# A graph layer on one core: mixer work moved from VectorE to ScalarE, the mixer's finish moved from the gather to the tail, one gather product split through PSUM, and fewer empty instructions on GpSimd

### What is the reference?

```python
# message passing: gather the rows of dst, weight them, sum them by src
w = silu(silu(edge_attr @ fc_w1 / sqrt(8)) @ fc_w2 / 8) @ fc_w3 / 8
wA, wB, wC, wD = split(w, 4, axis=1)
es, ev = ys[dst], yv[dst]
m0a = wA * es * sh0
m0b = wD * einsum('eud,ed->eu', ev, sh1) * INV_SQRT3
m1a = wB[:, :, None] * es[:, :, None] * sh1[:, None, :]
m1b = wC[:, :, None] * ev * sh0[:, :, None]
ns, nv = segment_sum(concat(m0a, m0b), src), segment_sum(concat(m1a, m1b), src)
...
# mixer, per node: q, k, v of 16 groups x 32, scaled onto a ball
out = (v k^T) q / (sum(v) + ATT_EPS)             # relu on q and k
ft = logmap0(proj(expmap0(out))) @ w_res + b_res
fx = proj(expmap0(ft))                           # min(tanh(n), maxn) * ft / n
...
x = x + gnn(layernorm(x)) + mixer(layernorm(x))
x = x + experts(layernorm(x))
```

### What does the change do?

In the mixer, ScalarE makes `kr` (a relu) and `den` (a scale and a bias) where VectorE did. In the gather, the product with `y`'s first 64 columns, one instruction with 512 columns, becomes two of 256: one writes `scaled`, in PSUM, and the later product (`raised`) reads it there and not in SBUF. Of `finish` only the scale with the bias and the sum of squares stay beside the gather; the norm, the tanh and the factor are formed in the tail for all tiles at once, and a new operation `joined` for each tile adds the scaled mixer result to x, which the tail now loads itself. In the sort every second empty instruction goes, in the gather three of four.

```diff
             # sort, GpSimd
-                pool.nop(nofuse=True)
+                if slot % 2 == 0:
+                    pool.nop(nofuse=True)
                 pool.indirect_dma_start(e.sorted_d, bass.IndirectOffsetOnAxis(ap=idx[:, slot:slot + 1], axis=0),
...
             # mixer, VectorE
-                mark(dve.tensor_scalar(kr, qkv[:, :, 1], 0.0, None, ALU.max))
...
-                mark(dve.tensor_scalar(den, qkv[:, :, 2], kap, MIN_NORM, ALU.mult, ALU.add))
-                dve.wait_ge(mv, LINKS * t + 8)
-                dve.sem_inc(cat_used, 1)
...
-                if place in (15, 17, 19):
+                if place in (17, 19, 21):
...
-                if place == 21:
+                if place == 22:
                     attention(t)
...
             # mixer, ScalarE
+                if place == 10:
+                    free(act, mv, LINKS * (t - 1) + 2)
+                    act.activation(kr, qkv[:, :, 1], ACT.Relu).then_inc(mix_a, 1)
+                if place == 15:
+                    act.wait_ge(mv, LINKS * t + 6)
+                    act.activation(den, qkv[:, :, 2], ACT.Identity, scale=kap, bias=tiny).then_inc(mix_a, 1)
...
             # gather, GpSimd
+                pool.nop(nofuse=True)
                 for t in range(TP):
-                    pool.nop(nofuse=True)
                     pool.indirect_dma_start(y[k][:, t], None, e.y_d, bass.IndirectOffsetOnAxis(
...
             # gather, VectorE
-                dve.tensor_tensor(blocks(k)[:, :, 0::7],
-                                  y[k][:, :, 0:MUL].rearrange("p t (o u) -> p t o u", o=1).broadcast_to([P, TP, 2, MUL]),
-                                  pay[k][:, :, 0:2 * MUL].rearrange("p t (x u) -> p t x u", x=2),
-                                  ALU.mult).then_inc(prod, 1)
+                dve.tensor_tensor(scaled, y[k][:, :, 0:MUL], pay[k][:, :, MUL:2 * MUL], ALU.mult).then_inc(prod, 1)
+                dve.tensor_tensor(blocks(k)[:, :, 0], y[k][:, :, 0:MUL], pay[k][:, :, 0:MUL], ALU.mult
+                                  ).then_inc(prod, 1)
...
-                                  blocks(k)[:, :, 7:8].broadcast_to([P, TP, 3, MUL]),
+                                  scaled.rearrange("p t (o u) -> p t o u", o=1).broadcast_to([P, TP, 3, MUL]),
...
             # gather, finish on VectorE (g == 0 stays)
-                if g == 2:
-                    dve.wait_ge(fin_n, 2 * u + 1)
-                    dve.tensor_scalar(far, far, MIN_NORM, None, ALU.max).then_inc(fin, 1)
-                    dve.wait_ge(fin, FIN * u + 2)
-                    dve.reciprocal(near, far).then_inc(fin, 1)
-                if g == 4:
-                    dve.wait_ge(fin_n, 2 * u + 2)
-                    dve.tensor_scalar(bent, bent, MAXN, None, ALU.min).then_inc(fin, 1)
-                    dve.wait_ge(fin, FIN * u + 4)
-                    dve.tensor_tensor(near, near, bent, ALU.mult).then_inc(fin, 1)
-                    dve.wait_ge(fin, FIN * u + 5)
-                    dve.scalar_tensor_tensor(out=mix_t, in0=mix_t, scalar=near, in1=x_t, op0=ALU.mult, op1=ALU.add
-                                             ).then_inc(xm_rdy, 1)
...
             # gather, finish on ScalarE
-                    act.activation(junk, mix_t, ACT.Square, accum_out=near).then_inc(fin_s, 1)
-                    act.wait_ge(fin_s, u + 1)
-                    act.activation(far, near, ACT.Sqrt).then_inc(fin_n, 1)
-                if g == 3:
-                    act.wait_ge(fin, FIN * u + 2)
-                    act.activation(bent, far, ACT.Tanh).then_inc(fin_n, 1)
+                    act.wait_ge(ft, u + 1)
+                    free(act, ft_sq, u)
+                    act.activation(junk, mix_t, ACT.Square, accum_out=col(nf2, u)).then_inc(ft_sq, 1)
...
             # tail
-                sp.dma_start(raw(e, i), e.mix_d[i * P:(i + 1) * P, :]).then_inc(x_ld[i % NX], 16)
+                sp.dma_start(raw(e, i), io["x"][i * P:(i + 1) * P, :]).then_inc(x_ld[i % NX], 16)
+                sp.dma_start(mixed[:, i % NX], e.mix_d[i * P:(i + 1) * P, :]).then_inc(x_ld[i % NX], 16)
...
+            link(dve.tensor_scalar(nf2, nf2, MIN_NORM, None, ALU.max))
+            link(dve.reciprocal(dl, nf2))
+            dve.wait_ge(a, 3)
+            link(dve.tensor_scalar(th, th, MAXN, None, ALU.min))
+            link(dve.tensor_tensor(dl, dl, th, ALU.mult))
...
+            def joined(i):
+                dve.wait_ge(x_ld[i % NX], X0 + 32 * (i // NX + 1))
+                dve.scalar_tensor_tensor(out=raw(e, i), in0=mixed[:, i % NX], scalar=col(dl, i), in1=raw(e, i),
+                                         op0=ALU.mult, op1=ALU.add).then_inc(xm, 1)
...
-            tile_steps_unrolled((node, 2), (added, 5), (inverse, 4), (moments, 7), (stats, 6), (spread, 8), (normed, 9))
+            tile_steps_unrolled((node, 2), (added, 5), (joined, 4), (inverse, 4), (moments, 7), (stats, 6), (spread, 8), (normed, 9))
```

More of the change, by code:

```diff
@@ L377, in phase_sort @@
     o2 = st[:, 9]
+    tiny = mixr.take(1)
     S = e.sem
@@ L405, in phase_sort @@
     h_in, h_rdy, m_done, m_out, nrm = (S(n) for n in ("mix_in", "h_ready", "mix_product", "mix_copied", "mix_norm"))
-    m_sq, mv, cat_used, att_rdy, t_done, o2_rdy, aT, res, r_out, r_st = (S(n) for n in (
-        "mix_squares", "mix_vec", "cat_used", "att_ready", "att_transposed", "att_square", "attT_ready", "res_done",
+    m_sq, mv, mix_a, att_rdy, t_done, o2_rdy, aT, res, r_out, r_st = (S(n) for n in (
+        "mix_squares", "mix_vec", "mix_act", "att_ready", "att_transposed", "att_square", "attT_ready", "res_done",
         "res_copied", "res_stored"))
-    LINKS = 13
+    LINKS = 11
     TALLY = 44
@@ L710, in norm @@
                 if j == 6:
+                    dve.memset(tiny, MIN_NORM).then_inc(mw_rdy, 1)
                     dve.wait_ge(mw_ld, 16 * 3)
@@ L779, in factor @@
                 mark(dve.tensor_scalar(r2, r2, MIN_NORM, None, ALU.max))
+                dve.wait_ge(mv, LINKS * t + 3)
+                mark(dve.reciprocal(r2, r2))
                 dve.wait_ge(mv, LINKS * t + 4)
-                mark(dve.reciprocal(r2, r2))
+                mark(dve.tensor_scalar(r2, r2, ATANH_MAXN, 1.0, ALU.mult, ALU.min))
                 dve.wait_ge(mv, LINKS * t + 5)
-                mark(dve.tensor_scalar(r2, r2, ATANH_MAXN, 1.0, ALU.mult, ALU.min))
-                dve.wait_ge(mv, LINKS * t + 6)
                 mark(dve.tensor_tensor(kap, r2[:, 0:1], r2[:, 1:2], ALU.min))
-                dve.wait_ge(mv, LINKS * t + 7)
-                mark(dve.tensor_scalar(den, qkv[:, :, 2], kap, MIN_NORM, ALU.mult, ALU.add))
-                dve.wait_ge(mv, LINKS * t + 8)
-                dve.sem_inc(cat_used, 1)
             def attention(t):
-                dve.wait_ge(mv, LINKS * t + 11)
+                dve.wait_ge(mv, LINKS * t + 9)
                 mark(dve.scalar_tensor_tensor(out=qv, in0=qv, scalar=kap, in1=den, op0=ALU.mult, op1=ALU.mult))
                 mark(dve.tensor_scalar(ks, ks, kap, kap, ALU.mult, ALU.mult))
-                dve.wait_ge(mv, LINKS * t + 13)
+                dve.wait_ge(mv, LINKS * t + 11)
                 free(dve, t_done, t)
@@ L807, in mix @@
                 if place == 11:
-                    dve.wait_ge(mv, LINKS * t + 1)
+                    dve.wait_ge(mix_a, 2 * t + 1)
                     mark(dve.tensor_reduce(ks, kr, AX.X, ALU.add))
@@ L811, in mix @@
                     factor(t)
-                if place in (15, 17, 19):
-                    n = (place - 15) // 2
+                if place in (17, 19, 21):
+                    n = (place - 17) // 2
+                    dve.wait_ge(mix_a, 2 * t + 2)
                     part = den[:, (0, 6, 11)[n]:(6, 11, GROUPS)[n]]
                     mark(dve.reciprocal(part, part))
-                if place == 21:
+                if place == 22:
                     attention(t)
@@ L961, in mix @@
                     if n == 0:
-                        free(act, cat_used, t)
+                        free(act, mv, LINKS * (t - 1) + 1)
+                        free(act, mix_a, 2 * t)
                     act.activation(cat[:, at:at + w], bank[:, 0:w], ACT.Copy).then_inc(m_out, 1)
@@ L979, in mix @@
                     act.activation(attT.rearrange("p a b -> p (a b)"), wide[:, :], ACT.Copy).then_inc(aT, 1)
-                if place == 24:
+                if place == 25:
                     act.wait_ge(att_rdy, t + 1)
@@ L1121, in mix @@
                     if isinstance(t, int) and t == 0:
-                        pe.wait_ge(mw_rdy, NCH)
+                        pe.wait_ge(mw_rdy, NCH + 1)
                     pe.wait_ge(m_out, 4 * t + (place - 4))
@@ L1189, in phase_gather @@
     ends = [e.banks[TP + 1 + k % 2][:, :].rearrange("p (t c u) -> p t c u", t=TP, c=2) for k in range(TP)]
-    whole = e.banks[TP + 3][:, 0:TP * MUL].rearrange("p (t u) -> p t u", t=TP)
+    whole, scaled = (e.banks[TP + 3][:, h * TP * MUL:(h + 1) * TP * MUL].rearrange("p (t u) -> p t u", t=TP)
+                     for h in range(2))
```

(78 more changed lines are left out.)

### Where does the old version spend its time?

The page is one execution under the profiler, slowest core; times in us unless marked ns, Lnnn a source line. Parts: engine busy times, 40 slices in busy tenths (PEclk is TensorE's granted clock), DMA queues, the critical chain, the costliest instruction groups (busy, mean ns, idle before and its releaser), DMA issues. The chain is left out here.

```text
span 5000.7 us, 105247 instructions
## 1 busy us (share of the span) xinstructions
PE 4190.2 (84%) x16332; PEld 2299.5 (46%) x16333; DVE 3783.7 (76%) x8510; ACT 3314.5 (66%) x10451; POOL 3475.2 (69%) x3494
## 2 busy tenths in 40 slices
PE   4888989878888888758888888888888888888898
PEld 3666555566666666512222222222222222226566
DVE  8766666788889888858888788888887888878223
ACT  5454333377777777448878788788877888877221
POOL 4777777777777777767777777777777777762500
PEclk9999999999999999979999999999999999999999
DMA  4444444444444444357777777777777777763000
GB/s 135 138 155 155 153 150 149 139 137 134 133 134 134 133 134 133 116 158 206 208 206 206 204 205 203 203 210 207 207 205 204 207 207 203 208 170 109 30 17 26
DMA packets 511289, 796.29 MB, mean 159 GB/s; under 512 B 167271, under 2 KB 283879, under 8 KB 510956
## 3 DMA queue, kind: packets, MB, share of 16 engines
q1 hardware_dynamic: 351212, 351.88, 26.8%
q0 software_dynamic: 159744, 441.38, 25.8%
HBM read 524.47 MB, written 268.45 MB: 159 GB/s over the span
## 5 line engine op out<-in xcount | busy, mean ns | idle before, releaser
L1261 POOL DMA_INDIRECT region_c<-y_d,scratch x1712 | 1782.1, 1041 | 553.7 <-issue 416.9
L1431 PE MATMUL ring<-region_c,scratch 128*128 128x512 f32 x3424 | 1740.0, 631 | 364.4 <-DVE region_c L1328 363.8
L535 POOL DMA_INDIRECT sorted_d<-scratch x1616 | 1591.5, 985 | 549.6 <-issue 493.5
L1037 PE MATMUL ring<-scratch 128*128 128x256 f32 x3232 | 895.9, 401 | 249.8 <-DVE scratch L626 156.2
L1431 PEld LDWEIGHTS ring<-region_c,scratch 128*128 128x128 f32 x3424 | 591.8, 193 | 1009.6 <-issue 1009.6
L1370 ACT ACTIVATE bank<-region_c,scratch 128x64 f32<-128x64 f32 x3424 | 956.0, 302 | 23.3 <-DMA region_c<-y_d,scratch 23.0
L1037 PEld LDWEIGHTS ring<-scratch 128*128 128x128 f32 x3232 | 574.7, 192 | 518.7 <-DVE scratch L626 225.4
L1379 ACT ACTIVATE acc<-ring x857 | 503.5, 588 | 459.9 <-PE ring L1431 345.2
L1370 ACT ACTIVATE scratch<-region_c,scratch 128x64 f32<-128x64 f32 x1712 | 574.4, 336 | 5.8 <-issue 5.1
L1290 DVE TENSOR_TENSOR region_c<-region_c,scratch 128x512 f32<-128x512 f32 x428 | 296.4, 693 | 329.3 <-DMA region_c<-y_d,scratch 326.7
L1307 DVE TENSOR_TENSOR region_c<-region_c,scratch 128x768 f32<-128x768 f32 x428 | 420.0, 981 | 0.0
(11 more groups left out here) (306 smaller groups left out, 6385.8 us busy)
## 6 DMA issues: line engine op xcount, KB each, us to landing
scratch<-sorted_d SPq DMA_DIRECT2D x856, 262.0 KB, 3.5
region_c<-y_d,scratch POOLq DMA_INDIRECT x1712
sorted_d<-scratch POOLq DMA_INDIRECT x1616
region_c<-conv_d SPq DMA_DIRECT2D x49, 384.0 KB
conv_d<-acc SPq DMA_DIRECT2D x72, 256.0 KB, 2.4
scratch<-in_a_dram SPq DMA_DIRECT2D x101, 64.0 KB
y_d<-acc SPq DMA_DIRECT2D x49, 128.0 KB
sc_d<-acc SPq DMA_DIRECT2D x49, 128.0 KB
```

Of the source, the lines that this page charges most:

```text
L535: pool.indirect_dma_start(e.sorted_d, bass.IndirectOffsetOnAxis(ap=idx[:, slot:slot + 1], axis=0), rows[:, slot], None).then_inc(put[slot] ...
L1037: mm = pe.matmul(bank_w[s][:, k * D:(k + 1) * D], h2T[h][:, q * P:(q + 1) * P], w3z[:, k], start=True, stop=True)
L1261: pool.indirect_dma_start(y[k][:, t], None, e.y_d, bass.IndirectOffsetOnAxis(ap=pay[k][:, t, DST:DST + 1].bitcast(U32), axis=0)).then_inc( ...
L1431: mm = pe.matmul(e.ring[:, bass.ds(now, 512)], hot[k][:, t], msg[k][:, t], start=False, stop=(t % 2 == 1), skip_group_check=True)
```

### How long did it take before?

| | before |
|---|---|
| profiled execution | 5002.91 us, span 5000.7 us |
| granted TensorE clock, mean | 0.972 |
| TensorE, VectorE, ScalarE, GpSimd busy | 84%, 76%, 66%, 69% |
| sort, about 0 to 2150 us | 1616 scatters |
| gather, about 2150 to 4500 us | 1712 gathers |
| tail, about 4500 to 4640 us | 49 tiles |
| experts, to the end | 49 tiles |

### What was predicted before the run?

The prediction took both long stages, sort and gather, to go at GpSimd's pace. It summed 5014 - 63 (empty instructions) - 35 (stretched transfers) + 25 (tail) = 4941 us, range 4850 to 5030.

### Did it help?

The edit hardly moved the run time (-0.23%).

The kernel after takes 5003.81 us (median of 8 runs, 4998.51 to 5006.78) against 5013.18 us before (median of 8 runs). The ratio is 0.9977, with a 95% interval of 0.9967 to 0.9988: a gain of 0.1% to 0.3%, where 1.5% was forecast. The profiled executions don't show this gain: the one of before has a span of 5000.7 us and took 5002.91 us, less than any of its eight timed runs; the one of after has 5001.9 us. So differences of a few us between stages, read from one execution each, are not to be trusted.

A forecast was written before the change was run, and what follows sets the result against it.

The forecast's parts named there:

- The other way that the forecast named: Whole kernel: empty instructions were free, stretching stays, only the tail's 25 us is left, so about 5039 us.
- The empty instructions: Sort (808) and gather (1284): removing 2092 from GpSimd's 0.30 us gaps saves 0.03 us each, 63 us less.
- The stretched transfers: Sort and gather: less VectorE work beside GpSimd's transfers takes back a fifth of 179 us stretching, 35 us less.
- the 179 us: Stretching of GpSimd's transfers above 0.96 us: 139 us in the gather, 40 us in the sort.
- The tail: Tail: one more VectorE operation for each of 49 tiles, 23 us, and about 2 us for the new chain: 25 us more.
- Work moved between VectorE and ScalarE gains nothing by itself.: Both long stages: TensorE, VectorE and ScalarE, busy 0.85, 0.81 and 0.81, could follow a GpSimd up to a tenth faster.

### Why was the prediction wrong?

**The main cause: ScalarE's gather loop came to lie 8 instructions further on, and its stalls took back what the gather had gained.** The change made the kernel 0.23% faster, 9 us by the medians, where 73 us were forecast. Two steps of the forecast failed: 63 of the 73 us were for empty instructions that were never in the program, and the sum had no term for where ScalarE's gather loop lies. At an equal, nearly stall-free place of that loop the change is worth 49 us: with 60 instructions that wait for nothing put ahead of the loop in both kernels, the one before takes 4966.4 us and the changed one 4917.2 us. Without them the change moves the loop by 8 instructions, to where its stall at each of 47 returns is 5.0 us instead of 3.9 us (medians). The kernel before with nothing but such a move by 8 instructions takes 5040.0 us, 0.8% more than unmoved, and its gather 34 us more. In the changed kernel this cancels the gather's gain of 30 us (2310.0 to 2279.8 us with both loops moved by 60 instructions), and the gather measures +4 us, beside -22 us in the sort and +18 us in the tail. Against the changed kernel with its loop moved by 60 instructions, GpSimd was idle in the gather for 48 us more (601.8 and 553.6 us), and its transfers there took 25 us more (1738.4 and 1713.0 us).

The other way that the forecast named, 5039 us, had the empty instructions free and the transfers stretched as before. Its first half came true and its second did not. That the time stayed so near to the old one comes of effects that happen to cancel: shorter transfers in both long stages, against the loop's new place and the longer tail.

That the stall is the fetching of instructions is shown by the instruction queue. It moved 299 packets in the changed kernel and 75 with the loop moved by 60 instructions, while the idle time of about 5 us at ScalarE's return to a new round went away. Of the packets, 242 lie in the loop's 48 rounds in the changed kernel and 7 in the moved one. Why a move by 8 instructions makes the stall longer stays open: the kernel before has 297 packets with it and without it. The Trainium skill, "Runtime: NRT & Kernel Launch", section "Instruction fetch mechanics", says that most engines hold 32 KiB of instructions in 16 KiB blocks of 256, and that a branch to a block outside of that window waits for a fetch. Worked out from those figures, as an estimate, a loop of 298 instructions that touches two blocks stays held, and one that touches three is fetched anew each round. The trace agrees in that fetches in every round came and went with the place alone; their size fits roughly, about 5 packets of 8 KB a round where three blocks would be 6. That three blocks are touched at the old place is an inference from this; no run here shows the block borders themselves.

**The empty instructions: 63 us forecast, 0 found.** This step failed outright. The prediction took it as given that the 2092 empty instructions stood in the 0.30 us gaps and gave each 0.03 us. But those without a wait never get into the program, and the change removed only such ones: GpSimd has 447 instructions in the program before and after and executed 6639 in both traces, and the gap is 0.30 us in both.

**The stretched transfers: 35 us forecast, about 60 us found.** The forecast held that GpSimd's transfers take longer while VectorE works beside them, and gave the change a fifth of the 179 us. Its direction was right and its size too small. In the sort the scatters shrank by 21.4 us, and by 30 us with the mixer part alone (1591.5 to 1561.7 us); GpSimd's idle time stayed the same there (549.6 and 549.4 us), so all of it came off the stage. In the gather the split product with its read from PSUM was worth 37 us: with it undone and the loop moved by 60 instructions, the gather went from 2279.8 to 2316.5 us. Together it is about 60 us. The Trainium skill, "SBUF — State Buffer", section "SBUF: two separate sides", says that GpSimd and VectorE contend for one pair of SBUF ports, which a VectorE operation with two SBUF inputs holds while it runs, against a GpSimd operation that reads SBUF. The trace agrees so far as that the split, which leaves the later product one SBUF input, took 43 us off the transfers (1755.9 to 1713.0 us). No run here shows whether the operand in PSUM or the shorter instruction did it, or that the ports are the reason.

**The tail: 25 us forecast, 18 us found.** The forecast added one more operation of VectorE for each of 49 tiles at its full length. The step held in the main, and its size was too large. The tail now goes at VectorE's pace, which is busy for 25.00 of 25 us in the stretch from 4550 us where it had been busy for 23.60 us, and 49 operations of 488 ns were added:

```profile
L1547 DVE SCALAR_TENSOR_TENSOR acc<-scratch,stat,acc 128x256 f32<-128x256 f32 x49 | 23.9, 488 | 0.0
```

```profile
4550.00:4575.00 25.00, 24.05 (x161) 16.39 (x160) 25.00 (x91) 19.64 (x90) 6.29 (x11) 1.00 0.57 159
```

VectorE was busy for 130.6 us between the tail's start and the experts, against 108.7 us before. In the same 25 us before, TensorE was busy for all of them, so it may be TensorE that had set the pace; a part of VectorE's added time then fell into its former idle time. With the loop moved by 60 instructions in both kernels the tail grew by 14 us (145.8 to 160.2 us). For this price `finish` left the gather, which bought nothing there: with the split undone, the gather took 2316.5 us against 2310.0 us of the kernel before, both with the loop moved by 60 instructions.

**"Work moved between VectorE and ScalarE gains nothing by itself."** It missed in the sort. Neither engine set the pace, but with the mixer part of the change alone, which takes two operations off VectorE, the scatters beside them took 30 us less and the stage ended 31 us earlier.

### What carries over to other kernels?

When an edit changes how many instructions stand ahead of a long loop, look at the instruction queue's packets and at idle time put down to "issue" at the loop's return before judging the edit; time both versions with the loop at the same place, one where it does not stall. Here the place alone was worth 0.8% in either direction in the kernel before, more than the change. Ask first whether an instruction that is to be saved is in the built program, and where GpSimd sets the pace, look at what VectorE reads beside it and not only at who is busy.

### What did the runs show that had not been expected?

- Sixteen satisfied waits, eight instructions executed once, cost 40 us in 5000 us, and 120 of them gained 34 us in the kernel before (5000.5 to 4966.4 us). In the changed kernel 120 of them brought its ratio to the kernel before from 0.9977 to 0.9829, some 74 us.
- A stall of one engine shows itself in another's durations. With ScalarE's stalls gone, GpSimd's transfers in the gather of the kernel before took 1749.3 us instead of 1782.1 us; the longer ones lie in the steps behind a stall: in the fourth step of a round they took 1206 ns on average with the loop moved by 8 instructions and 1029 ns with it moved by 60. That VectorE's denser work after a stall does this fits, but no run isolates it.
- The second loop of the gather, with 295 instructions and no `finish`, made almost no fetches in the kernel before and after, so length alone doesn't decide it. In the changed kernel moved by 60 instructions it is this loop that stalls, 4.27 and 5.40 us at its two returns, with three packets or more at each: a place that spares one loop can burden the next.
